# Gated linear attention between two expert layers: waits for constants moved to their first reader, and separate buffers and banks for the last chunk's output

### What does this kernel compute?

```python
q = (x @ Wq).reshape(B, N, NH, DK).transpose(0, 2, 1, 3)      # NH = 4, DK = 64
k = (x @ Wk).reshape(B, N, NH, DK).transpose(0, 2, 1, 3)
v = (x @ Wv).reshape(B, N, NH, DV).transpose(0, 2, 1, 3)      # DV = 128
gk = (x @ Wgk + bgk).transpose(0, 2, 1)
gk = jax.nn.log_sigmoid(gk) / GLN
o = _chunk_simple_gla(q, k, v, gk)
o = o.transpose(0, 2, 1, 3)
g = (x @ Wg).reshape(B, N, NH, DV)
on = o * jax.lax.rsqrt(jnp.mean(o * o, axis=-1, keepdims=True) + EPS) * gnorm_w
o = on * (g * jax.nn.sigmoid(g))
...
x = x + 0.5 * _L0_ffn_ref(_layernorm(x, axis=-1), ...)
x = x + _L0_attn_ref(_layernorm(x, axis=-1), ...)
x = x + 0.5 * _L0_ffn_ref(_layernorm(x, axis=-1), ...)
```

### What does the change do?

TensorE's two waits for constants, which stood ahead of its whole schedule, stand behind the first batch's decay logits and q and k products: the one for `upto` and the zeroed tiles before the running sums of the decay, the one for `select` before the matmul that reads it. For the last chunk of the last batch, the output steps take a second set of tiles, `final`: SBUF tiles that the last chunk has otherwise finished with (`tanh_g`, `gap_exp`, half of `score`, `cum`), three new small ones, and the banks `g_ps` and `v_ps` in place of `y_ps`. Its waits are those on the last readers of these tiles.

```diff
+Out = namedtuple("Out", "o32 sq sum mean rstd gated oT turn_ps y_ps")
...
+        usual = Out(o32, o_sq, o_sum, o_mean, o_rstd, o_gated, oT, y_ps, y_ps)
+
+        final = Out(tanh_g, gap_exp, sb("last_sum", [P, NH]), sb("last_mean", [P, NH]), sb("last_rstd", [P, NH]),
+                    score[:, 0, :, :].rearrange("p h t -> p (h t)"), cum[:, :, :].rearrange("p h t -> p (h t)"), g_ps, v_ps)
...
-            def norm_out(b, c):
+            def norm_out(b, c, o=usual):
...
-                if before(b, c, 1):
+                if o is final:
+                    dve.wait_ge(o_done, n)
+                elif before(b, c, 1):
                     dve.wait_ge(oT_done, n)
...
-            def out_copy(b, c):
+            def out_copy(b, c, o=usual):
                 n = GT * b + c
                 act.wait_ge(o_done, n + 1)
-                if before(b, c, 1):
+                if o is final:
+                    act.wait_ge(gated, n + 1)
+                    act.wait_ge(masked, n + 1)
+                elif before(b, c, 1):
                     act.wait_ge(o_gated_done, n)
                     act.wait_ge(sum_done, n)
-                act.activation(o32[:, :], o_ps[:, :], ACT.Copy).then_inc(o_copied, 1)
+                act.activation(o.o32[:, :], o_ps[:, :], ACT.Copy).then_inc(o_copied, 1)
...
-            def out_turned_copy(b, c):
+            def out_turned_copy(b, c, o=usual):
                 n = GT * b + c
                 act.wait_ge(oT_done, n + 1)
-                if before(b, c, 1):
+                if o is final:
+                    act.wait_ge(gap_done, n + 1)
+                elif before(b, c, 1):
                     act.wait_ge(y_done, n)
-                act.activation(oT[:, :], y_ps[:, :], ACT.Copy).then_inc(oT_copied, 1)
+                act.activation(o.oT[:, :], o.turn_ps[:, :], ACT.Copy).then_inc(oT_copied, 1)
...
                     pe.wait_ge(decay_done, b + 1)
+                    if not before(b, c, 1):
+                        pe.wait_ge(const_ready, 2)
                     pe.matmul(k_ps[:, COL:COL + BY_HEAD], upto[:, :], decay[:, 0:BY_HEAD], start=True, stop=True)
...
+                if not before(b, c, 1):
+                    pe.wait_ge(selected, 1)
                 for h in range(NH):
                     last = pe.matmul(cum_ps[:, h * P:(h + 1) * P], select[:, NH * c + h, :], cum_rows[:, :], start=True, stop=True)
...
-            def turn_out(b, c):
+            def turn_out(b, c, o=usual):
                 n = GT * b + c
                 pe.wait_ge(o_gated_done, n + 1)
-                if before(b, c, 1):
+                if o is final:
+                    pe.wait_ge(gated, n + 1)
+                elif before(b, c, 1):
                     pe.wait_ge(y_added, n)
...
-                product(y_ps[:, 0:D], [(oT[:, h * P:(h + 1) * P], wo_scaled[:, h, :]) for h in range(NH)]).then_inc(y_done, 1)
+                if o is final:
+                    pe.wait_ge(v_copied, GT * b + c + 1)
+                product(o.y_ps[:, 0:D], [(o.oT[:, h * P:(h + 1) * P], wo_scaled[:, h, :]) for h in range(NH)]).then_inc(y_done, 1)
...
             pe.wait_ge(w_ready, 1)
             pe.wait_ge(loaded, 64)
-            pe.wait_ge(const_ready, 2)
-            pe.wait_ge(selected, 1)
             schedule(pe, slot, drain)
```

More of the change, by code:

```diff
@@ L8 @@
+from collections import namedtuple
 from contextlib import ExitStack
@@ L1328, in _, with out_rsqrt @@
             pool.wait_ge(const_ready, 2)
-            def out_rsqrt(b, c):
+            def out_rsqrt(b, c, o=usual):
                 n = GT * b + c
                 wait_apart(pool, k, sum_done, n + 1)
-                pool.tensor_scalar(o_mean[:, :], o_sum[:, :], 1.0 / DV, EPS, ALU.mult, ALU.add).then_inc(mean_done, 1)
+                pool.tensor_scalar(o.mean[:, :], o.sum[:, :], 1.0 / DV, EPS, ALU.mult, ALU.add).then_inc(mean_done, 1)
                 pool.wait_ge(mean_done, n + 1)
-                pool.tensor_tensor(o_rstd[:, :], o_mean[:, :], k.neg_half[:, 0:NH], ALU.pow).then_inc(o_rstd_done, 1)
+                pool.tensor_tensor(o.rstd[:, :], o.mean[:, :], k.neg_half[:, 0:NH], ALU.pow).then_inc(o_rstd_done, 1)
             def slot(b, c, more):
@@ L1344, in drain @@
                 out_rsqrt(B - 1, GT - 2)
-                out_rsqrt(B - 1, GT - 1)
+                out_rsqrt(B - 1, GT - 1, final)
             pool.tensor_tensor(select[:, :, :], k.ident[:, 0:BY_HEAD].unsqueeze(2).to_broadcast([P, BY_HEAD, P]),
@@ L1463, in update, with square_sum, swish_out @@
                 last.then_inc(state_done, 1)
-            def square_sum(b, c):
+            def square_sum(b, c, o=usual):
                 n = GT * b + c
                 dve.wait_ge(sq_done, n + 1)
-                if before(b, c, 1):
+                if o is usual and before(b, c, 1):
                     dve.wait_ge(mean_done, n)
-                dve.tensor_reduce(o_sum[:, :], o_sq[:, :, :], AX_X, ALU.add).then_inc(sum_done, 1)
-            def swish_out(b, c):
-                dve.tensor_tensor(o32[:, :], o32[:, :], gate[:, c % 2, :], ALU.mult).then_inc(o_swished, 1)
-            def norm_out(b, c):
+                dve.tensor_reduce(o.sum[:, :], o.sq[:, :, :], AX_X, ALU.add).then_inc(sum_done, 1)
+            def swish_out(b, c, o=usual):
+                dve.tensor_tensor(o.o32[:, :], o.o32[:, :], gate[:, c % 2, :], ALU.mult).then_inc(o_swished, 1)
+            def norm_out(b, c, o=usual):
                 n = GT * b + c
@@ L1478, in norm_out, with add_out @@
                 dve.wait_ge(o_rstd_done, n + 1)
-                if before(b, c, 1):
+                if o is final:
+                    dve.wait_ge(o_done, n)
+                elif before(b, c, 1):
                     dve.wait_ge(oT_done, n)
-                dve.tensor_tensor(o_gated[:, :].rearrange("p (h d) -> p h d", h=NH), o32[:, :].rearrange("p (h d) -> p h d", h=NH),
-                                  o_rstd[:, :].unsqueeze(2).to_broadcast([P, NH, DV]), ALU.mult).then_inc(o_gated_done, 1)
-            def add_out(b, c):
+                dve.tensor_tensor(o.gated[:, :].rearrange("p (h d) -> p h d", h=NH), o.o32[:, :].rearrange("p (h d) -> p h d", h=NH),
+                                  o.rstd[:, :].unsqueeze(2).to_broadcast([P, NH, DV]), ALU.mult).then_inc(o_gated_done, 1)
+            def add_out(b, c, o=usual):
                 n = GT * b + c
@@ L1487, in add_out @@
                 xt = k.x[:, n, :]
-                dve.tensor_tensor(xt, y_ps[:, 0:D], xt, ALU.add).then_inc(y_added, 1)
+                dve.tensor_tensor(xt, o.y_ps[:, 0:D], xt, ALU.add).then_inc(y_added, 1)
             def slot(b, c, more):
@@ L1527, in drain @@
                 norm_out(*before_last)
-                square_sum(*last)
-                swish_out(*last)
-                norm_out(*last)
+                square_sum(*last, final)
+                swish_out(*last, final)
+                norm_out(*last, final)
                 add_out(*before_last)
-                add_out(*last)
+                add_out(*last, final)
             split(0)
@@ L1596, in front @@
                 act.activation(tanh_g[:, :], g_ps[:, :], ACT.Tanh, scale=0.5).then_inc(tanh_done, 1)
-            def out_copy(b, c):
+            def out_copy(b, c, o=usual):
                 n = GT * b + c
                 act.wait_ge(o_done, n + 1)
-                if before(b, c, 1):
+                if o is final:
+                    act.wait_ge(gated, n + 1)
+                    act.wait_ge(masked, n + 1)
+                elif before(b, c, 1):
                     act.wait_ge(o_gated_done, n)
                     act.wait_ge(sum_done, n)
-                act.activation(o32[:, :], o_ps[:, :], ACT.Copy).then_inc(o_copied, 1)
+                act.activation(o.o32[:, :], o_ps[:, :], ACT.Copy).then_inc(o_copied, 1)
                 act.wait_ge(o_copied, n + 1)
-                act.activation(o_sq[:, :, :].rearrange("p h d -> p (h d)"), o32[:, :], ACT.Square).then_inc(sq_done, 1)
-            def out_turned_copy(b, c):
+                act.activation(o.sq[:, :, :].rearrange("p h d -> p (h d)"), o.o32[:, :], ACT.Square).then_inc(sq_done, 1)
+            def out_turned_copy(b, c, o=usual):
                 n = GT * b + c
                 act.wait_ge(oT_done, n + 1)
-                if before(b, c, 1):
+                if o is final:
+                    act.wait_ge(gap_done, n + 1)
+                elif before(b, c, 1):
                     act.wait_ge(y_done, n)
-                act.activation(oT[:, :], y_ps[:, :], ACT.Copy).then_inc(oT_copied, 1)
+                act.activation(o.oT[:, :], o.turn_ps[:, :], ACT.Copy).then_inc(oT_copied, 1)
             def slot(b, c, more):
@@ L1628, in drain @@
                 out_copy(B - 1, GT - 2)
-                out_copy(B - 1, GT - 1)
+                out_copy(B - 1, GT - 1, final)
                 out_turned_copy(B - 1, GT - 2)
-                out_turned_copy(B - 1, GT - 1)
+                out_turned_copy(B - 1, GT - 1, final)
             schedule(act, slot, drain)
```

(16 more changed lines are left out.)

### Where does the old version spend its time?

How to read it: one execution, slowest core, us unless ns; L and a number is a source line. 1 busy time by engine, 2 the same in 40 slices (tenths; PEclk the granted TensorE clock), 3 DMA queues, 4 the chain that set the end, 5 groups by cost and what they waited for, 6 DMA issues and landing times. The chain is left out here.

```text
span 1234.3 us, 21353 instructions
## 1 busy us (share of the span) xinstructions
PE 1091.8 (88%) x6891; PEld 962.4 (78%) x6891; DVE 851.5 (69%) x1723; ACT 689.9 (56%) x1164; POOL 456.5 (37%) x471
## 2 busy tenths in 40 slices
PE   3799789999999589999999999858988999999991
PEld 2588689888998578788888888646887888889980
DVE  6697355666667477877877876668964666666658
ACT  5544365666667255566466566364435666666640
POOL 3202345677764311221211110131032776767420
PEclk9999799999999889999999999889998999999996
DMA  7101455666663211101001000040033666666639
GB/s 256 56 1 43 128 194 187 193 191 191 194 194 119 77 43 36 35 0 34 34 0 34 1 1 1 1 153 18 1 91 99 192 199 191 192 189 199 180 123 337
DMA packets 89736, 136.00 MB, mean 110 GB/s; under 512 B 9124, under 2 KB 58184, under 8 KB 89672
## 3 DMA queue, kind: packets, MB, share of 16 engines
q1 hardware_dynamic: 74080, 94.13, 24.0%
q0 software_dynamic: 14976, 40.91, 10.8%
q10 hardware_dynamic: 616, 0.16, 0.1%
HBM read 102.14 MB, written 33.03 MB: 110 GB/s over the span
## 5 line engine op out<-in xcount | busy, mean ns | idle before, releaser
L913 PE MATMUL ffn_out_ps<-ffn_w_hi,ffn_h_hi 128*128 128x256 f32 x880 | 254.9, 290 | 14.3 <-DVE x L640 10.5
L418 POOL DMA_INDIRECT ffn_rows_in<-xn_rows,slot_tokens x156 | 179.3, 1149 | 198.7 <-issue 174.5
L913 PE MATMUL ffn_out_ps<-ffn_w_lo,ffn_h_hi 128*128 128x256 f32 x880 | 250.9, 285 | 0.0
L913 PE MATMUL ffn_out_ps<-ffn_w_hi,ffn_h_lo 128*128 128x256 f32 x880 | 250.8, 285 | 0.0
L426 POOL DMA_INDIRECT slot_y<-ffn_rows_out,slot_outs x156 | 173.8, 1114 | 159.0 <-DVE ffn_rows_out L651 121.1
L534 ACT ACTIVATE ffn_h_hi<-ffn_h 128x512 fp32r<-128x512 f32 (+1 forms) x248 | 138.2, 585 | 115.1 <-PE ffn_out_ps L913 115.0
L618 DVE TENSOR_TENSOR ffn_h_lo<-ffn_h,ffn_h_hi 128x512 fp32r<-128x512 f32 (+1 forms) x248 | 146.8, 627 | 77.3 <-ACT ffn_h_hi L534 77.1
L913 PEld LDWEIGHTS ffn_out_ps<-ffn_w_hi,ffn_h_hi 128*128 128x128 f32 x880 | 170.6, 194 | 16.9 <-issue 9.3
L913 PEld LDWEIGHTS ffn_out_ps<-ffn_w_lo,ffn_h_hi 128*128 128x128 f32 x880 | 170.7, 194 | 0.5
L913 PEld LDWEIGHTS ffn_out_ps<-ffn_w_hi,ffn_h_lo 128*128 128x128 f32 x880 | 170.7, 194 | 0.0
L525 ACT ACTIVATE ffn_h<-ffn_hid_ps,job_b 128x512 f32<-128x512 f32 (+1 forms) x184 | 111.8, 621 | 92.8 <-PE ffn_hid_ps L900 88.4
(11 more groups left out here) (309 smaller groups left out, 2329.7 us busy)
## 6 DMA issues: line engine op xcount, KB each, us to landing
ffn_w_in<-in_rw SPq DMA_DIRECT2D x92, 512.0 KB, 3.8
attn_expert_out<-slot_y SPq DMA_DIRECT2D x8, 1024.0 KB, 5.6
combine_got<-slot_y SPq DMA_DIRECT2D x8, 1024.0 KB, 12.0
ffn_b_in<-in_rb SPq DMA_DIRECT2D x46, 128.0 KB, 4.1
x<-in_x SPq DMA_DIRECT2D x4, 1024.0 KB, 6.9
ffn_w_in<-in_sw SPq DMA_DIRECT2D x8, 512.0 KB, 4.1
xn_rows<-ffn_early SPq DMA_DIRECT2D x8, 512.0 KB, 2.9
xn_rows<-ffn_h SPq DMA_DIRECT2D x8, 512.0 KB, 2.9
```

Of the source, the lines that this page charges most:

```text
L418: pool.indirect_dma_start(rows_in[j.at][:, t, :], None, dram["xn_rows"], bass.IndirectOffsetOnAxis(ap=k.slot_tokens[:, j.cols + t:j.cols + ...
L913: last = pe.matmul(out_ps[:, t // 2, (t % 2) * D:(t % 2 + 1) * D], h[:, c, t * P:(t + 1) * P], w2[:, c, :], start=(c == 0 and n == 0 and t ...
```

### What were the times without the change?

| | before |
|---|---|
| median of 3 runs | 1233.31 us (1232.05 to 1235.85) |
| profiled execution: its own time | 1235.99 us |
| profiled execution: span | 1234.3 us |
| TensorE busy | 88% of the span |
| VectorE busy | 69% |
| ScalarE busy | 56% |
| GpSimd busy | 37% |
| attention, first transposes to the last addition to x | 427.6 to 804.8 us |

### What was predicted before the run?

The prediction took one chain at each end of attention, not an engine's total, to set the time. Head 2.0 plus drain 1.6 gave 3.6 us less, so 1229.7 us, range 1226.8 to 1232.6.

### What happened to the run time?

New time over old: 0.996, so close to no change.

The change makes the kernel a little faster: the mean time after (1227.31 us) over the mean time before (1232.25 us) is 0.996, with a 95% interval of 0.9945 to 0.9974. That is about 4.9 us less, between 3.2 and 6.8.

| | before | after |
|---|---|---|
| median of 20 runs | 1231.56 us | 1227.78 us |
| range | 1226.77 to 1236.88 | 1222.99 to 1232.93 |
| span of the profiled execution | 1234.3 us | 1223.4 us |

What follows compares the result with a forecast made beforehand.

Steps and rivals of the forecast that it cites:

- The head, forecast 2.0 us: Start of attention: decay logits no longer wait for the selection matrix, products start about 2.5 us earlier; counted as 2.0 us.
- The drain, forecast 1.6 us: End of attention: last chunk's output copy some 1.7 us earlier, last transposes not waiting for the addition; counted 1.6 us.
- Nothing is given back, and the shift is whole: After attention's drain: six middle batches keep their order, and behind a barrier the second feed-forward stage shifts whole.
- The way to slower, a later rise of the clock: Attention's products and first chunk stay at TensorE's low clock: about 3 us net loss, about 1235 us; chance of slower 0.08.

### Why was the prediction right in its mechanism and wrong in its size?

The main cause of the measured outcome: two waits at the ends of attention became shorter, and nothing behind them gave that back. TensorE no longer waits 5.56 us for a matrix that its first products do not read, which takes 2.1 us off the head (from attention's first transposes to the first matmul of the running sums; a mean over seven traced kernels). The last chunk no longer shares buffers and a bank with the chunk before it, which takes 1.2 to 1.9 us off the drain (from the last chunk's first output matmul to the end of the last addition to x) where TensorE's clock is about alike. Together that is 3.3 to 4.0 us, 0.27 to 0.33% of 1231.56 us; the runs' 4.9 us less has an interval of 3.2 to 6.8 and holds it, near its lower end.

The prediction forecast 3.6 us less, 0.29%, a change just inside 0.3%, while the larger of its chances, 0.48, was for more than 0.3%; measured were 0.4% (0.26 to 0.55%), 1.3 us more than forecast. The 3.6 us lies inside that interval, too. The forecast time, 1229.7 us, was counted down from 1233.31, the median of three runs; over 20 runs the kernel before took 1231.56, and 3.6 us off that is 1228.0, beside the measured 1227.78.

- **The head, forecast 2.0 us: right in size, with one condition missed.** It was said that of 4.2 us about 1.5 would become a wait for VectorE's subtraction and the products would start 2.5 us earlier. The traces show a new wait of 1.63 us and a start 2.53 us earlier. It was also said that part of this goes if the clock rises no earlier. The clock did rise earlier, but by less than the products: the first one that was in part fast started 14.47 us after the first transposes before and 12.81 after. So 11 of the 24 q and k products were slow (over 0.55 us) after the change and 8 before, which took 0.50 us back, and the head came out 2.03 us shorter. With the waits moved alone the kernel took 0.998 of its time (0.9962 to 0.9998).
- **The drain, forecast 1.6 us: the term that was mis-sized.** The steps were right: the last chunk's copy starts 2.03 us after its first output matmul instead of 3.82, so 1.8 us earlier (1.7 forecast); the projection before it starts 0.48 us earlier (0.5 forecast); the last transposes wait for nothing. But the term took the projection at the low clock, 3.78 us, as it stood in the one profile of before, and put a change of clock at nothing. The profile of after showed projections of 3.42 and 1.99 us and a drain 3.53 us shorter. With the new buffers and banks alone both projections took 3.78 us again, and the drain 14.70 us against 15.92 of before: 1.22 us less. With TensorE kept busy by extra matmuls, so that both projections took 1.99 us, the new drain took 10.71 us against 12.58 of the old: 1.87 us less. The gain of the shorter waits thus hangs on the clock, and that the forecast lay between the two values is luck, as it asked for neither.
- **Nothing is given back, and the shift is whole: right.** The stretch from the running sums to the last chunk took 342.96 us before and 342.99 after. Behind the drain, ScalarE's first normalization of the second expert stage starts 4.37 us after the last addition to x before and 4.38 after.
- **The way to slower, a later rise of the clock: not seen.** The slow products went from 8 to 11, which cost 0.50 us of the head's gain and no more.

What stays open: the moved waits and the new buffers and banks, each timed alone, came to about 2.5 and 2.6 us less, 1.1 us more in sum than the 4.0 us that their traced stretches would give at the most. Their intervals are 4.4 and 5.5 us wide, so it need not mean anything. The mean clock of each run points to an answer: within each kernel the time falls as the clock rises (before, from 1236.97 us at 0.957 to 1227.71 at 0.967). A straight line of time against clock, with one slope for the 59 runs of the four kernels that were timed ten times or more, puts the whole change 3.1 us below before at like clock (4.3 without that, in these runs), the moved waits alone 1.8 and the buffers and banks alone 1.9, each give or take about 1 us. This is an estimate, and the clock is in part the change's own effect; but by it some of what the runs show beyond the traced stretches goes with the clock. Whether the shorter gaps in the drain bring the high clock more often was not settled: of the drains without extra matmuls, those with the old buffers had their last projection at 1.99 us in one of two executions, those with the new ones in two of three (one of the three with a wait put back).

Of the 10.9 us between the two profiled spans, 5.4 lie in the expert stages, which no line of the change touches. They do sort by the change in part: in the seven kernels traced, the part before attention took 426.1 to 427.6 us with the old drain and 422.9 to 425.5 with the new, and the part behind it 429.5 to 430.6 against 426.5 to 426.7, but 430.3 in the new drain with extra matmuls. The first part ends before any changed instruction runs. In the last part a ScalarE step of the expert stage still starts 106.61 to 106.65 us behind the drain in all seven, and they come apart later. So the shorter waits do not show as their cause; whether the layout of the changed program plays a part, or chance, no run tests, and some of the 4.9 us may lie there.

### What carries over to other kernels?

Look at what each wait ahead of a whole schedule protects, and move it to the first instruction that reads it; then look for the next input of that instruction, because the time saved ends at the second-latest one. Where a gain is a microsecond or two on a TensorE that idles, a projection's duration in one profile is a draw and not a constant: compare stretches whose granted clock is alike, or fill the gaps with matmuls that nothing reads, in both kernels, to fix the clock. A difference between two profiled spans is worth splitting at unchanged instructions before any of it is put down to the change.

### What did the runs show of the hardware that was not expected?

The last projection's 8 matmul records took 3.78 us with the last chunk's new buffers alone (granted clock of the drain 0.65) and 1.99 us with the whole change (0.86), behind the same wait of 0.69 us. Eighteen extra matmuls that nothing reads, put into TensorE's waits, took the drain of before from 15.92 to 12.58 us (granted clock 0.68 and 1.00), although they add work. VectorE's subtraction of 128x1024 took 4.51 us beside GpSimd's 4.03 us of work on SBUF and 1.23 us without it.
